# Cross-attention and mixture of experts on one core: the second normalisation's statistics move from VectorE to ScalarE, and the tail's steps change order

## The chip, the cores and the metric

The kernel runs on one core of one Trainium2 chip. A core has a matrix engine (TensorE, in the profile PE, its weight loads PEld), VectorE (DVE), ScalarE (ACT), GpSimd (POOL) and SyncE (SP, which here issues DMAs). Each engine runs its own list of instructions in order and waits on semaphores. The metric is the device time of one execution in microseconds; lower is better.

## The reference

Two batches of 512 tokens with 128 features, 1024 tokens in all; 16 attention heads of 8 features over 77 context rows per batch; 8 experts with 512 hidden units, two experts per token, at most 512 tokens for each expert.

```python
x = x + cross_attention(layernorm(x), ctx)       # softmax over 77 keys, then Wo
xn = layernorm(x)                                # the second normalisation
logits = xn @ Wg                                 # 8 experts
idx1, idx2 = the two best experts; w1, w2 = their softmax gates, scaled to sum to 1
xe[e, position of the token in e] = xn           # tokens beyond the capacity are dropped
y[e] = gelu(xe[e] @ W1[e] + b1[e]) @ W2[e] + b2[e]
out = x + w1 * y[idx1, pos1] + w2 * y[idx2, pos2]
```

`layernorm` is `(x - mean) / sqrt(var + 1e-5)` along the 128 features, without learned factors.

## The kernel before

Work is cut into 8 token tiles of 128 rows (`TILES`), four to a batch. Everything is written out by hand: for each engine a list of steps, and a semaphore for each dependence.

**The attention loop** runs over k = 0 to 11 on every engine, as a software pipeline. In turn k, TensorE makes the scores of tile k, transposes the shifted scores of tile k-1 in three pieces (`turns`), makes the weighted values of tile k-2 (`weigh`), projects tile k-3 with Wo (`project`), transposes the normalised rows of tile k-4 (`turn_x2`, line 1154) and multiplies them with Wg (`project_logits`). The order in one turn is: scores, pieces 0 and 1 of `turns`, `project_logits`, `turn_x2(k-4)`, `project(k-3)`, piece 2 of `turns`, `weigh(k-2)`. `turn_x2` waits until GpSimd has normalised the rows (`xn2_done`).

VectorE in turn k: `reciprocal` and `divide` of tile k-3 (after `weigh`), `maximum` of tile k's scores, `residual` of tile k-3 (line 793, waits for `project`; writes `X1`, the residual stream), `shift` of tile k (line 773: scores minus their maximum), `stats_of(k-3)` (line 798, one bn_stats of the 128x128 tile of `X1`), `low_x2(k-4)` (line 808), `moments_of(k-3)` (line 804, one bn_aggr to mean and variance).

ScalarE in turn k: `exps(k-1)` (three pieces, each after its piece of `turns`), then `high_x2(k-4)` (line 617, a copy after `turn_x2`).

GpSimd splits the experts' weights into a high and a low part (`split_w1`, `split_w2`) and puts `norm2(t)` between the splits: variance + eps (line 495), to the power -0.5 (line 496), and the normalised rows `xrow` (line 497). SyncE writes `xrow` to DRAM for the later gathers.

From turn 8 on no scores are left, and the first chunks of the experts are threaded into the drain by the tables `DRAIN_UP`, `DRAIN_HIDDEN`, `DRAIN_LOW` and `DRAIN_DOWN`: `up(n)` makes a hidden chunk on TensorE, `hidden(n)` on ScalarE is its Gelu (line 625, the first one behind a table load) and its high part (line 632), `low(n)` on VectorE its low part (line 815), `down(n)` the second matmul. `up(4)` waits for `low` of chunk 1 to be done. In turn 9 ScalarE's list is `hidden(0)`, `high_x2(5)`, `hidden(1)`; in turn 10 it is `hidden(2)`, `hidden(3)`, `high_x2(6)`, `hidden(4)`. In turn 10 VectorE's list begins with `low(1)`, then `reciprocal(7)` and `divide(7)`, which `project(7)` and, behind it on TensorE, `up(4)` follow.

**The experts.** 12 units of work (experts, or half of the tokens with an expert), each 4 chunks of 512 hidden columns times tokens; high and low parts make three matmuls of each product. Four of the experts gather their tokens (`fetch_rows`) and scatter their results to DRAM (`send_rows`, GpSimd); the others add theirs straight into `X1` with their gates (`combine`, line 991).

**The tail.** When the last scatter has landed, SyncE loads the scattered results back in four pieces, `mixed[c]` for choice c = 0, 1 and each half of the tokens (512 rows). GpSimd multiplies choice 0 with its gates (line 556, four instructions a half), ScalarE choice 1 (line 686, four a half). VectorE's `add_mixed(h)` adds both to `X1` (lines 1001 and 1005, one instruction of 128x512 each). The last unit's results belong to the second half: ScalarE copies them out of PSUM in two pieces after both of its gatings (line 693), TensorE transposes them (line 1316), and `combine_last` (line 1017, four instructions of 128x128) adds them after the second `add_mixed`. The output leaves in three transfers: the first half of the tokens, then two quarters.

Of the kernel before, what the change touches and what calls it, by code (L numbers as in the profile page):

```python
# [5 lines left out]
BATCH, SEQ, EMB = 2, 512, 128  # L6
# [8 lines left out]
P = 128  # L15
# [61 lines left out]
def xattn_moe(nc, x, par_a, par_b, bias_o, w1, w2, const, out):  # L77
# [8 lines left out]
    with ctx:  # L86
        def sb(name, shape, dt=f32):
            return ctx.enter_context(nc.sbuf_tensor(name, shape, dt))

        def sems(names):  # L90
            return [ctx.enter_context(nc.semaphore(n)) for n in names.split()]
# [9 lines left out]
        def B(name):  # L101
            return pb[:, col_b[name][0]:col_b[name][1]]

        def C(name):
# [27 lines left out]
        probs = sb("probs", [P, 2, WIDTH])  # L132
        rec = sb("rec", [P, 2, P])
        attnT = sb("attnT", [P, 2, P])
        stats2 = sb("stats2", [P, 2, 6])
        mv2 = sb("mv2", [P, 2, 2])
        ln2 = sb("ln2", [P, 2, 2])
        xrow = sb("xrow", [P, TILES, EMB])
        small_i = sb("small_i", [P, P], mybir.dt.int32)
# [78 lines left out]
            "scored max_done shift_done turned exp_done")  # L218
        weighted, rec_done, attn_done, projected, x1_done = sems(
            "weighted rec_done attn_done projected x1_done")  # L220
        stats2_done, moments2_done, xn2_done, xn2_turned, x2_hi_done, x2_done = sems(
            "stats2_done moments2_done xn2_done xn2_turned x2_hi_done x2_done")
        logits_done, logits_shifted, tanh_done, root_done, squared = sems(
            "logits_done logits_shifted tanh_done root_done squared")
        masks_done, placed, spots_done, chunks_done, parts_done, inverted, rows_done = sems(
# [8 lines left out]
        xe_loaded = sems(" ".join(f"xe_loaded{i}" for i in range(SPARSE)))  # L234
        xe_turned, xe_hi_done, xe_done, y_out, y_turned, y_used = sems(
            "xe_turned xe_hi_done xe_done y_out y_turned y_used")
        mixed_gated, mixed_pool_gated, mixed_first, mixed_added, out_ready, stored = sems(
            "mixed_gated mixed_pool_gated mixed_first mixed_added out_ready stored")
        mixed_done = sems(" ".join(f"mixed_done{i}" for i in range(SPARSE)))
        mixed_loaded = [sems("mixed_loaded00 mixed_loaded01"), sems("mixed_loaded10 mixed_loaded11")]  # L240

# [155 lines left out]
        def _(pool):  # L397
            chain = [0]

            def link(ins):  # L400

                chain[0] += 1
                ins.then_inc(pool_chain, 1)
                pool.wait_ge(pool_chain, chain[0])
# [86 lines left out]
            def norm2(t):  # L491

                p = t % 2
                pool.wait_ge(moments2_done, t + 1)
                link(nc.gpsimd.tensor_scalar(ln2[:, p, 0:1], mv2[:, p, 1:2], LN_EPS, None, ALU.add))
                link(nc.gpsimd.tensor_tensor(ln2[:, p, 1:2], ln2[:, p, 0:1], neg_half[:, 0:1], ALU.pow))
                nc.gpsimd.tensor_scalar(xrow[:, t, :], X1[:, t, :], mv2[:, p, 0:1], ln2[:, p, 1:2],  # L497
                                        ALU.subtract, ALU.mult).then_inc(xn2_done, 1)

            for e in range(2):  # L500
                split_w1(e)
# [60 lines left out]
        def _(act):  # L562
# [52 lines left out]
            def high_x2(t):  # L615
                act.wait_ge(xn2_turned, t + 1)
                nc.scalar.activation(x2_hi[:, t * P:(t + 1) * P], turned_x2, ACT.Copy)\
                    .then_inc(x2_hi_done, 1)

            def hidden(n):  # L620

                m, c, r = n // HCH, n % HCH, n % RING
                act.wait_ge(up_done, n + 1)
                at = expert_of(m) * HCH + c
                nc.scalar.activation(score[:, r, :], score[:, r, :], ACT.Gelu,  # L625
                                     bias=B("b1")[:, at:at + 1]).then_inc(gelu_done, 1)
                if by_dve(n):
                    return
                act.wait_ge(gelu_done, n + 1)
                if n >= RING:  # L630
                    act.wait_ge(down_done, n - (RING - 1))
                nc.scalar.activation(h_hi[:, r, :], score[:, r, :], ACT.Copy).then_inc(h_hi_done, 1)  # L632
# [17 lines left out]
            for k in range(TILES + 4):  # L650
                if 0 <= k - 1 < TILES:
                    exps(k - 1)
                if k == 1:
                    copy_norm(2)
                    act.wait_ge(ld_pb, 16)
                if k == 2:
                    high_q(2)

                for j in DRAIN_HIDDEN.get((k, FIRST), []):
                    hidden(j)  # L660
                if 0 <= k - 4 < TILES:
                    high_x2(k - 4)
                for j in DRAIN_HIDDEN.get((k, LAST), []):
                    hidden(j)
            act.wait_ge(mixed_emptied, 16 * TOP_K * HALVES)
            copy_out(0)
            for n in range(drained(DRAIN_HIDDEN), STEPS):
# [11 lines left out]
                    copy_out(COPY_OUT_AT[n])  # L679
                if n in XE_HIGH_AT:  # L680
                    high_xe(XE_HIGH_AT[n])
            act.wait_ge(gates_done, 1)
            for h in range(HALVES):
                act.wait_ge(mixed_loaded[1][h], 16)
                for t in range(h * HT, (h + 1) * HT):
                    last = nc.scalar.activation(mixed[:, 1, t, :], mixed[:, 1, t, :], ACT.Copy,
                                                scale=gate_of[:, 1, t:t + 1])
                last.then_inc(mixed_gated, 1)
            act.wait_ge(down_done, STEPS)
            act.wait_ge(y_turned, UNITS - Y_RING)  # L690
            for a in range(0, HALF, PIECE):
                m, e = UNITS - 1, expert_of(UNITS - 1)
                nc.scalar.activation(y_sb[:, m % Y_RING, a:a + PIECE], y_bank[m % 2][:, a:a + PIECE], ACT.Identity,
                                     bias=B("b2")[:, e:e + 1]).then_inc(y_out, 1)


        @block.vector
        def _(dve):
# [94 lines left out]
                nc.vector.tensor_tensor(X1[:, t, :], projection, Xb[:, t, :], ALU.add)\  # L793
                    .then_inc(x1_done, 1)

            def stats_of(t):
                dve.wait_ge(x1_done, t + 1)
                nc.vector.bn_stats(stats2[:, t % 2, :], X1[:, t, :]).then_inc(stats2_done, 1)

            def moments_of(t):  # L800
                dve.wait_ge(stats2_done, t + 1)
                if t >= 2:
                    dve.wait_ge(xn2_done, t - 1)
                nc.vector.bn_aggr(mv2[:, t % 2, :], stats2[:, t % 2, :]).then_inc(moments2_done, 1)

            def low_x2(t):
                dve.wait_ge(x2_hi_done, t + 1)
                nc.vector.tensor_tensor(x2_lo[:, t * P:(t + 1) * P], turned_x2,
# [9 lines left out]
            for k in range(TILES + 4):  # L818
                for j in DRAIN_LOW.get((k, FIRST), []):
                    low(j % RING, h_hi_done, j + 1)  # L820
                if 0 <= k - 3 < TILES:
                    reciprocal(k - 3)
                    divide(k - 3)
                for j in DRAIN_LOW.get((k, MIDDLE), []):
                    low(j % RING, h_hi_done, j + 1)
                if k < TILES:
                    maximum(k)
                if 0 <= k - 3 < TILES:
                    residual(k - 3)
                if k < TILES:  # L830
                    if k == 0:
                        low_q(1)
                    shift(k)
                if 0 <= k - 3 < TILES:
                    stats_of(k - 3)
                if 0 <= k - 4 < TILES:
                    low_x2(k - 4)
                if 0 <= k - 3 < TILES:
                    moments_of(k - 3)
                if k == 0:  # L840
                    values(0)
                    dve.wait_ge(ld_bo, 16)
                    dve.wait_ge(bias_projected, 1)
                    nc.vector.tensor_tensor(bias_all[:], bias_bank, bo_all[:], ALU.add).then_inc(bias_summed, 1)
                if k == 1:
                    values(1)
                if k == 2:
                    low_q(2)
                for j in DRAIN_LOW.get((k, LAST), []):
                    low(j % RING, h_hi_done, j + 1)  # L850
# [142 lines left out]
                        op0=ALU.mult, op1=ALU.add)  # L993
                last.then_inc(y_used, 1)

            def add_mixed(h):

                tt = slice(h * HT, (h + 1) * HT)
                dve.wait_ge(y_used, UNITS - 1)
                dve.wait_ge(mixed_pool_gated, h + 1)  # L1000
                nc.vector.tensor_tensor(X1[:, tt, :], X1[:, tt, :], mixed[:, 0, tt, :], ALU.add)\
                    .then_inc(mixed_first, 1)
                dve.wait_ge(mixed_first, h + 1)
                dve.wait_ge(mixed_gated, h + 1)
                nc.vector.tensor_tensor(X1[:, tt, :], X1[:, tt, :], mixed[:, 1, tt, :], ALU.add)\
                    .then_inc((out_ready, mixed_added)[h], 1)

            def combine_last():

                m = UNITS - 1  # L1010
                dve.wait_ge(mixed_added, 1)
                turned_y = [b.rearrange("p (t e) -> p t e", e=EMB) for b in (y_turn_bank, xe_bank)]
                for j in range(HT):
                    t = half_of(m) * HT + j
                    at = t * EXPERTS + expert_of(m)
                    dve.wait_ge(y_turned, m + 1 + j // 2)
                    last = nc.vector.scalar_tensor_tensor(
                        out=X1[:, t, :], in0=turned_y[j // 2][:, j % 2, :], scalar=gate[:, at:at + 1],
                        in1=X1[:, t, :], op0=ALU.mult, op1=ALU.add)
                    if j % 2 == 1:  # L1020
                        last.then_inc(out_ready, 1)

            routing = {CHOICE_AT: [shift_logits, first_choice], SECOND_AT: [second_choice_a, second_choice_b],
                       SPOTS_AT: [spots_of_choices], CHUNKS_AT: [chunks_of_choices], MODS_AT: [mods_of_choices], ROOT_AT: [root_of_exp],
# [1 line left out]
            for n in range(drained(DRAIN_LOW), STEPS):  # L1026
# [12 lines left out]
                    combine(COMBINE_AT[n])  # L1039
                if n in XE_LOW_AT:  # L1040
                    low_xe(XE_LOW_AT[n])
            for h in range(HALVES):
                add_mixed(h)
            combine_last()


        @block.tensor
# [311 lines left out]
```

## Time and profile before

| | us |
|---|---|
| three runs, median (lowest to highest) | 142.57 (141.6 to 143.04) |
| the profiled execution | 142.29 |
| its span from first to last instruction | 140.5 |
| TensorE busy in the span | 123.9 (88%) |
| VectorE busy | 106.2 (76%) |
| ScalarE busy | 91.3 (65%) |
| GpSimd busy | 94.6 (67%) |

The granted clock of TensorE was 0.988 of full speed on the mean. The profile takes one execution; its times count from the start of the span. "Idle before" is time that an engine sat waiting ahead of an instruction, with what ended the wait. Busy time of VectorE, ScalarE and GpSimd counts overlapping neighbours once.

### The profile page before, as it was taken

Reading aid. Unit: us, or ns where it says so; the run is one execution under the profiler, and the core shown is the slowest. Engines: PE = TensorE matmul, PEld = TensorE weight load, DVE = VectorE, ACT = ScalarE, POOL = GpSimd, SP = SyncE. Lnnn points to the kernel's source line nnn. Section 1 sums busy time; section 2 is a strip of 40 time slices with the busy share of each in tenths; the row PEclk is TensorE's granted clock in tenths of the full one; section 3 lists DMA queues with packets and bytes.
Section 4 is the critical chain, followed back from the end, with each engine's and each line's share of the span. In section 5 each row is a group of like instructions: output and inputs, shape, how many; then the busy total and the mean of one; then the engine's idle time right before and its main releaser. Section 6 shows DMA issues by size and latency. Waiting matters only on the chain.

```text
span 140.5 us, 2961 instructions
## 1 busy us (share of the span) xinstructions
PE 123.9 (88%) x1053; PEld 96.3 (69%) x1053; DVE 106.2 (76%) x228; ACT 91.3 (65%) x170; POOL 94.6 (67%) x138
## 2 busy tenths in 40 slices
PE   5977778759999998999999999999999999999920
PEld 2345647648877876887767878888888888888610
DVE  1569786987999936855899897878766766668863
ACT  4255425432534359749994985999989889797750
POOL 7747989986877784873000877778998777771450
PEclk9999999999999999999999999999999999999995
DMA  4898002452333233106000122334500110001822
GB/s 108 245 301 249 7 7 75 149 153 74 101 94 93 60 101 112 37 5 180 6 0 0 37 37 51 61 41 48 30 0 19 38 36 21 8 9 51 248 75 75
DMA packets 15789, 10.69 MB, mean 76 GB/s; under 512 B 1456, under 2 KB 14384, under 8 KB 15776
## 3 DMA queue, kind: packets, MB, share of 16 engines
q1 hardware_dynamic: 14464, 8.67, 21.0%
q0 software_dynamic: 1024, 1.49, 6.8%
q10 hardware_dynamic: 288, 0.37, 1.0%
q8 instruction: 8, 0.13, 0.4%
q14 instruction: 5, 0.04, 0.1%
HBM read 7.39 MB, written 3.74 MB: 79 GB/s over the span
## 4 chain that ended last, share of the span: by engine, by line
PE 37%; POOL 22%; DVE 16%; issue 8%; DMA 3%; ACT 1%; POOLq 1%; DVEq 0%; SPq 0%
PE score L1054 5%; PE score L1056 5%; PE score L1055 5%; PE bank L1056 5%; PE bank L1055 5%; PE bank L1054 5%; POOL w_lo L482 5%; POOL mixed_rows L543 4%; DVE shifted L773 3%; PE bank L1293 3%; POOL xrow L497 2%; POOL w_hi L479 2%; POOL shifted L556 2%; DMA shifted<-mixed_rows 2%; DVE mx L762 2%
## 5 line engine op out<-in xcount | busy, mean ns | idle before, releaser
L815 DVE TENSOR_TENSOR h_lo<-score,h_hi 128x512 fp32r<-128x512 f32 x48 | 32.7, 686 | 11.1 <-ACT h_hi L632 10.8
L625 ACT ACTIVATE score<-score,pb 128x512 f32<-128x512 f32 x48 | 31.7, 661 | 7.2 <-PE score L1056 6.1
L611 ACT ACTIVATE probs<-bank 128x512 f32<-128x512 f32 x24 | 13.5, 596 | 23.6 <-PE bank L1125 23.6
L632 ACT ACTIVATE h_hi<-score 128x512 fp32r<-128x512 f32 x42 | 25.1, 598 | 1.3
L482 POOL TENSOR_TENSOR w_lo<-w_raw,w_hi 128x512 fp32r<-128x512 f32 x16 | 20.5, 1283 | 1.3
L1054 PE MATMUL bank<-h_hi,w_lo 128*128 128x512 f32 x48 | 19.2, 400 | 0.2 <-DVE h_lo L815 0.2
L543 POOL DMA_INDIRECT mixed_rows<-xn,row_of x16 | 15.9, 991 | 4.9 <-issue 4.6
L1056 PE MATMUL bank<-h_hi,w_hi 128*128 128x512 f32 x48 | 18.9, 394 | 0.0
L1055 PE MATMUL bank<-h_lo,w_hi 128*128 128x512 f32 x48 | 18.8, 391 | 0.0
L523 POOL DMA_INDIRECT X<-x_rows,row_of x8 | 8.4, 1051 | 14.9 <-DVE row_of L945 12.8
L1125 PE MATMUL bank<-cst,shifted 128*128 128x128 f32 x96 | 13.5, 277 | 0.7 <-ACT probs L611 0.7
L1054 PE MATMUL score<-x_hi,w_lo 128*128 128x512 f32 x32 | 13.9, 435 | 0.0
L1125 PEld LDWEIGHTS bank<-cst,shifted 128*128 128x128 f32 x96 | 10.6, 141 | 3.0 <-issue 2.8
L1056 PE MATMUL score<-x_hi,w_hi 128*128 128x512 f32 x32 | 12.6, 395 | 0.0
L1055 PE MATMUL score<-x_lo,w_hi 128*128 128x512 f32 x32 | 12.6, 395 | 0.0
L762 DVE TENSOR_REDUCE mx<-score 128x16 f32<-128x1232 f32 x8 | 11.5, 1432 | 0.4 <-PE score L1113 0.4
L773 DVE TENSOR_TENSOR shifted<-score,mx 128x1232 f32<-128x1232 f32 x8 | 11.5, 1432 | 0.1
L1054 PEld LDWEIGHTS bank<-h_hi,w_lo 128*128 128x128 f32 x48 | 9.0, 188 | 2.8 <-DVE h_lo L815 0.6
L1056 PEld LDWEIGHTS bank<-h_hi,w_hi 128*128 128x128 f32 x48 | 9.0, 188 | 2.1
L1055 PEld LDWEIGHTS bank<-h_lo,w_hi 128*128 128x128 f32 x48 | 9.0, 188 | 1.9
L479 POOL TENSOR_SCALAR w_hi<-w_raw 128x512 fp32r<-128x512 f32 x16 | 9.9, 621 | 0.6
L523 POOL DMA_INDIRECT Xb<-x_rows,row_of x8 | 8.1, 1010 | 2.4 <-issue 2.4
(165 smaller groups left out, 259.8 us busy)
## 6 DMA issues: line engine op xcount, KB each, us to landing
w_raw<-in_w SPq DMA_DIRECT2D x16, 256.0 KB, 2.7
x_rows<-xrow SPq DMA_DIRECT2D x17, 64.0 KB, 1.6
mixed_rows<-y_sb SPq DMA_DIRECT2D x4, 256.0 KB, 5.2
shifted<-mixed_rows SPq DMA_DIRECT2D x4, 256.0 KB, 3.7
X<-in_x SPq DMA_DIRECT2D x2, 256.0 KB, 4.1
mixed_rows<-xn,row_of POOLq DMA_INDIRECT x16, 2.1
out<-X SPq DMA_DIRECT2D x1, 256.0 KB, 2.3
out<-X SPq DMA_DIRECT2D x2, 128.0 KB, 1.8
```

The source lines that it names most:

```text
L482: nc.gpsimd.tensor_tensor(lo[:, e, :], raw[:, u, :], hi[:, e, :].bitcast(f32), ALU.subtract).then_inc(signal, 1)
L523: nc.gpsimd.indirect_dma_start(xe[i][:, j, :], None, x_rows, bass.IndirectOffsetOnAxis(ap=row_of[:, j, i:i + 1], axis=0), bounds_check=ROW ...
L543: nc.gpsimd.indirect_dma_start(mixed_rows, bass.IndirectOffsetOnAxis(ap=row_of[:, j, i:i + 1], axis=0), y_row[:, i % 2, j, :], None, bound ...
L625: nc.scalar.activation(score[:, r, :], score[:, r, :], ACT.Gelu, bias=B("b1")[:, at:at + 1]).then_inc(gelu_done, 1)
L632: nc.scalar.activation(h_hi[:, r, :], score[:, r, :], ACT.Copy).then_inc(h_hi_done, 1)
L762: nc.vector.tensor_reduce(mx[:, t % 2, :].rearrange("p (g h) -> p g h", g=GROUPS), pair_view(score[:, :, 0:GCOLS]), AX.X, ALU.max).then_in ...
L773: nc.vector.tensor_tensor(o, pair_view(score[:, :, 0:GCOLS]), bc(m.unsqueeze(3), [P, GROUPS, GH, KEYS]), ALU.subtract)\
L815: nc.vector.tensor_tensor(h_lo[:, r, :], score[:, r, :], h_hi[:, r, :].bitcast(f32), ALU.subtract).then_inc(h_done, 1)
L1054: mm(o, w_lo, m_hi, start=start, stop=False)
L1055: mm(o, w_hi, m_lo, start=False, stop=False)
L1056: return mm(o, w_hi, m_hi, start=False, stop=stop)
L1125: last = turn(turned_bank[u % 2][:, (c - c0) * P:(c - c0 + 1) * P], shifted[:, t % 2, c * P:(c + 1) * P], ident)
```

## The change

The mean and the squared deviations of the second normalisation are made by ScalarE from `X1`: a copy with a row sum, a scaling of the sum to minus the mean, and a square of `X1` minus the mean with a row sum. The step stands in ScalarE's list behind `high_x2` and ahead of the later hidden chunks of the same turn. VectorE's `stats_of` and `moments_of` go. GpSimd's first step divides the sum by 128 and adds eps in one instruction.

In the tail ScalarE copies the last unit's results between its two gatings. VectorE adds the first half's mixed results, then the last unit's results, then the second half's mixed results; the last of these adds is cut in two pieces of 128x256, each of which releases one output transfer.

```diff
@@ def norm2(t):  (GpSimd)
-                pool.wait_ge(moments2_done, t + 1)
-                link(nc.gpsimd.tensor_scalar(ln2[:, p, 0:1], mv2[:, p, 1:2], LN_EPS, None, ALU.add))
+                pool.wait_ge(square2_done, t + 1)
+                link(nc.gpsimd.tensor_scalar(ln2[:, p, 0:1], square2[:, p:p + 1], 1.0 / EMB, LN_EPS, ALU.mult, ALU.add))
                 link(nc.gpsimd.tensor_tensor(ln2[:, p, 1:2], ln2[:, p, 0:1], neg_half[:, 0:1], ALU.pow))
-                nc.gpsimd.tensor_scalar(xrow[:, t, :], X1[:, t, :], mv2[:, p, 0:1], ln2[:, p, 1:2],
-                                        ALU.subtract, ALU.mult).then_inc(xn2_done, 1)
+                nc.gpsimd.tensor_scalar(xrow[:, t, :], X1[:, t, :], neg_mean2[:, p:p + 1], ln2[:, p, 1:2],
+                                        ALU.add, ALU.mult).then_inc(xn2_done, 1)
@@ ScalarE
+            def moments_of(t):
+                p = t % 2
+                act.wait_ge(x1_done, t + 1)
+                if t >= 1:
+                    act.wait_ge(square2_done, t)
+                nc.scalar.activation(x1_copy[:], X1[:, t, :], ACT.Copy, accum_out=sum2[:, p:p + 1])\
+                    .then_inc(sum2_done, 1)
+                act.wait_ge(sum2_done, t + 1)
+                if t >= 2:
+                    act.wait_ge(xn2_done, t - 1)
+                nc.scalar.activation(neg_mean2[:, p:p + 1], sum2[:, p:p + 1], ACT.Copy, scale=-1.0 / EMB)\
+                    .then_inc(mean2_done, 1)
+                act.wait_ge(mean2_done, t + 1)
+                nc.scalar.activation(x1_copy[:], X1[:, t, :], ACT.Square, bias=neg_mean2[:, p:p + 1],
+                                     accum_out=square2[:, p:p + 1]).then_inc(square2_done, 1)
...
                 if 0 <= k - 4 < TILES:
                     high_x2(k - 4)
+                if 0 <= k - 3 < TILES:
+                    moments_of(k - 3)
                 for j in DRAIN_HIDDEN.get((k, LAST), []):
                     hidden(j)
...
             act.wait_ge(gates_done, 1)
-            for h in range(HALVES):
-                (gate half h of choice 1)
+            gate_second(0)
             act.wait_ge(down_done, STEPS)
             (copy the last unit's results, two pieces)
+            gate_second(1)
@@ VectorE, attention loop
-                if 0 <= k - 3 < TILES:
-                    stats_of(k - 3)
                 if 0 <= k - 4 < TILES:
                     low_x2(k - 4)
-                if 0 <= k - 3 < TILES:
-                    moments_of(k - 3)
@@ VectorE, tail
-            for h in range(HALVES):
-                add_mixed(h)
+            add_first_half()
             combine_last()
+            add_second_half()
...
+            def add_second_half():
+                dve.wait_ge(y_used, UNITS)
+                dve.wait_ge(mixed_pool_gated, 2)
+                nc.vector.tensor_tensor(X1[:, HT:TILES, :], X1[:, HT:TILES, :], mixed[:, 0, HT:TILES, :], ALU.add)\
+                    .then_inc(mixed_first, 1)
+                dve.wait_ge(mixed_first, 2)
+                dve.wait_ge(mixed_gated, 2)
+                for a, b in OUT_TILES[1:]:
+                    nc.vector.tensor_tensor(X1[:, a:b, :], X1[:, a:b, :], mixed[:, 1, a:b, :], ALU.add)\
+                        .then_inc(out_ready, 1)
```

## Rows read from the trace of the kernel before

**Rows 1.** Page, part 4: the chain that ended last, its shares by engine

```profile
PE 37%; POOL 22%; DVE 16%; issue 8%; DMA 3%; ACT 1%; POOLq 1%; DVEq 0%; SPq 0%
```

**Rows 2.** Windows by stage: busy us (instructions) per engine, clock, DMA

```profile
41.60:46.30 4.70, 4.39 (x81) 3.74 (x79) 4.65 (x10) 1.85 (x4) 3.56 (x6) 1.00 0.28 84
...
76.00:115.00 39.00, 38.92 (x195) 31.96 (x194) 30.63 (x70) 33.66 (x57) 30.95 (x31) 1.00 0.24 36
```

**Rows 3.** Timeline of one turn of the attention loop: start us, us, engine, line

```profile
41.05 0.33 PE L1154 MATMUL bank<-cst,xrow 128*128 128x128 f32 x1 [0.30 <-POOL xrow L497]
...
41.64 0.29 DVE L793 TENSOR_TENSOR X<-bank,Xb 128x128 f32<-128x128 f32 x1
...
42.57 0.27 ACT L617 ACTIVATE x_hi<-bank 128x128 fp32r<-128x128 f32 x1
...
43.20 0.28 DVE L798 BATCH_NORM_STATS2 stats<-X 128x6 f32<-128x128 f32 x1
...
43.59 0.17 DVE L804 BATCH_NORM_AGGREGATE mv<-stats 128x2 f32<-128x6 f32 x1
...
45.70 0.33 PE L1154 MATMUL bank<-cst,xrow 128*128 128x128 f32 x1 [0.31 <-POOL xrow L497]
```

**Rows 4.** ScalarE's groups: count | busy us, mean ns of one | idle before

```profile
L686 ACT ACTIVATE shifted<-shifted,gate_of 128x128 f32<-128x128 f32 x8 | 2.6, 390 | 1.2 <-DMA shifted<-mixed_rows 1.2
...
L625 ACT ACT_TABLE_LOAD x1 | 1.3, 1283 | 0.0
...
L601 ACT ACTIVATE bv_rep<-pa 128x128 f32<-128x128 f32 x1 | 0.3, 297 | 0.0
...
L591 ACT ACTIVATE table<-neg_half 128x1 f32<-128x1 f32 x1 | 0.2, 203 | 0.0
```

**Rows 5.** Timeline, ScalarE, two squares that depend on each other

```profile
77.74 0.25 ACT L675 ACTIVATE r_c<-r_c 128x64 f32<-128x64 f32 x1
78.02 0.26 ACT L677 ACTIVATE r_c<-r_c 128x64 f32<-128x64 f32 x1
```

**Rows 6.** Chain of waits ahead of the first turn_x2: start us, us, what

```profile
28.43 1.27 POOL w_lo L482
```

**Rows 7.** Timeline of the loop's last turn and the drain

```profile
50.34 0.33 PE L1154 MATMUL bank<-cst,xrow 128*128 128x128 f32 x1
...
54.49 0.33 PE L1154 MATMUL bank<-cst,xrow 128*128 128x128 f32 x1 [0.47 <-POOL xrow L497]
...
55.03 0.66 ACT L625 ACTIVATE score<-score,pb 128x512 f32<-128x512 f32 x1
...
57.26 0.96 DVE L779 RECIPROCAL rec<-bank 128x128 f32<-128x128 f32 x1
...
59.21 0.48 PE L1054 MATMUL score<-x_hi,w_lo 128*128 128x512 f32 x1
```

**Rows 8.** Timeline of the tail

```profile
131.06 1.41 POOL L556 TENSOR_SCALAR shifted<-shifted,gate_of 128x128 f32<-128x128 f32 x4 [4.17 <-DMA shifted<-mixed_rows]
...
132.88 0.40 PE L1056 MATMUL bank<-h_hi,w_hi 128*128 128x512 f32 x1
...
133.19 2.37 POOL L556 TENSOR_SCALAR shifted<-shifted,gate_of 128x128 f32<-128x128 f32 x4 [0.71 <-DMA shifted<-mixed_rows]
133.90 1.28 ACT L686 ACTIVATE shifted<-shifted,gate_of 128x128 f32<-128x128 f32 x4 [0.79 <-DMA shifted<-mixed_rows]
133.94 0.69 DVE L1005 TENSOR_TENSOR X<-X,shifted 128x512 f32<-128x512 f32 x1
...
135.08 0.81 ACT L693 ACTIVATE y_sb<-bank,pb 128x256 f32<-128x256 f32 x2
...
135.59 0.80 PE L1316 MATMUL bank<-cst,y_sb 128*128 128x128 f32 x4 [2.31 <-ACT y_sb L693]
135.66 0.69 DVE L1001 TENSOR_TENSOR X<-X,shifted 128x512 f32<-128x512 f32 x1 [1.03 <-POOL shifted L556]
...
137.11 1.13 DVE L1017 SCALAR_TENSOR_TENSOR X<-bank,gate,X 128x128 f32<-128x128 f32 x4
```

More of the change, by code:

```diff
@@ L134, in xattn_moe @@
         attnT = sb("attnT", [P, 2, P])
-        stats2 = sb("stats2", [P, 2, 6])
-        mv2 = sb("mv2", [P, 2, 2])
+        sum2 = sb("sum2", [P, 2])
+        neg_mean2 = sb("neg_mean2", [P, 2])
+        square2 = sb("square2", [P, 2])
+        x1_copy = sb("x1_copy", [P, EMB])
         ln2 = sb("ln2", [P, 2, 2])
@@ L220, in xattn_moe @@
             "weighted rec_done attn_done projected x1_done")
-        stats2_done, moments2_done, xn2_done, xn2_turned, x2_hi_done, x2_done = sems(
-            "stats2_done moments2_done xn2_done xn2_turned x2_hi_done x2_done")
+        sum2_done, mean2_done, square2_done, xn2_done, xn2_turned, x2_hi_done, x2_done = sems(
+            "sum2_done mean2_done square2_done xn2_done xn2_turned x2_hi_done x2_done")
         logits_done, logits_shifted, tanh_done, root_done, squared = sems(
@@ L236, in xattn_moe @@
             "xe_turned xe_hi_done xe_done y_out y_turned y_used")
-        mixed_gated, mixed_pool_gated, mixed_first, mixed_added, out_ready, stored = sems(
-            "mixed_gated mixed_pool_gated mixed_first mixed_added out_ready stored")
+        mixed_gated, mixed_pool_gated, mixed_first, out_ready, stored = sems(
+            "mixed_gated mixed_pool_gated mixed_first out_ready stored")
         mixed_done = sems(" ".join(f"mixed_done{i}" for i in range(SPARSE)))
@@ L681, in _, with gate_second @@
                     high_xe(XE_HIGH_AT[n])
-            act.wait_ge(gates_done, 1)
-            for h in range(HALVES):
+            def gate_second(h):
                 act.wait_ge(mixed_loaded[1][h], 16)
@@ L688, in _ @@
                 last.then_inc(mixed_gated, 1)
+            act.wait_ge(gates_done, 1)
+            gate_second(0)
             act.wait_ge(down_done, STEPS)
@@ L794, in residual @@
                     .then_inc(x1_done, 1)
[L796 to L804, printed above, removed]
             def low_x2(t):
@@ L994, in combine, with add_first_half @@
                 last.then_inc(y_used, 1)
-            def add_mixed(h):
-                tt = slice(h * HT, (h + 1) * HT)
+            def add_first_half():
                 dve.wait_ge(y_used, UNITS - 1)
-                dve.wait_ge(mixed_pool_gated, h + 1)
-                nc.vector.tensor_tensor(X1[:, tt, :], X1[:, tt, :], mixed[:, 0, tt, :], ALU.add)\
+                dve.wait_ge(mixed_pool_gated, 1)
+                nc.vector.tensor_tensor(X1[:, 0:HT, :], X1[:, 0:HT, :], mixed[:, 0, 0:HT, :], ALU.add)\
                     .then_inc(mixed_first, 1)
[L1003 to L1006, printed above, removed]
+                dve.wait_ge(mixed_first, 1)
+                dve.wait_ge(mixed_gated, 1)
+                nc.vector.tensor_tensor(X1[:, 0:HT, :], X1[:, 0:HT, :], mixed[:, 1, 0:HT, :], ALU.add)\
+                    .then_inc(out_ready, 1)
             def combine_last():
                 m = UNITS - 1
-                dve.wait_ge(mixed_added, 1)
                 turned_y = [b.rearrange("p (t e) -> p t e", e=EMB) for b in (y_turn_bank, xe_bank)]
@@ L1019, in combine_last @@
                         in1=X1[:, t, :], op0=ALU.mult, op1=ALU.add)
-                    if j % 2 == 1:
-                        last.then_inc(out_ready, 1)
+                last.then_inc(y_used, 1)
+            def add_second_half():
[7 more added lines that the diff above has]
+                    nc.vector.tensor_tensor(X1[:, a:b, :], X1[:, a:b, :], mixed[:, 1, a:b, :], ALU.add)\
+                        .then_inc(out_ready, 1)
             routing = {CHOICE_AT: [shift_logits, first_choice], SECOND_AT: [second_choice_a, second_choice_b],
```

## The prediction

> **What bounds the kernel now.** I read the chain of waits first. Summed by engine [rows 1] it names no single owner: TensorE has 37% of the span, GpSimd 22%, VectorE 16%. So I cut the span into stages. From 76 to 115 us TensorE is busy for 38.92 of 39 us [rows 2]; a microsecond lost ahead of that stretch comes out at the end again, unless TensorE had idle time to swallow it. The change touches two places: the attention loop and its drain ahead of that stretch, and the tail behind it.
>
> In the loop one turn per token tile takes 4.65 us, from one transpose of the normalised rows (`turn_x2`, line 1154) at 41.05 to the next at 45.70 [rows 3]. I call its start T. VectorE is busy for 4.65 of 4.70 us there [rows 2], and it is tempting to call it the bound. But `residual` (line 793) starts 0.59 us after `turn_x2` at 41.64, and `project`, which releases it, stands behind `turn_x2` on TensorE; the distance is the same in the turns on either side. So the residual waits for TensorE, and what closes the loop is: turn_x2, 0.59 to the residual, 2.12 on to the end of the statistics (43.76, with the subtraction of the scores' maximum in between), 1.94 for GpSimd's three steps and the hop to the next turn_x2. That sums to 4.65. VectorE is nearly tied with this loop. The question is therefore not what VectorE gets rid of but when the statistics are ready after T.
>
> **Part A, statistics on ScalarE.** It removes per tile one bn_stats and one bn_aggr from VectorE: 0.28 and 0.17 long; less the 0.08 by which each overlaps its neighbour, 0.29 of VectorE's queue. It adds three ScalarE instructions, each waiting for the one before: a copy of 128x128 that sums, a 128x1 scaling, a 128x128 square that sums. They are queued behind `exps` and `high_x2`, and `exps`' third piece needs a transpose that TensorE makes after `project`; `high_x2` starts at 42.57, T+1.52 [rows 3]. It is 0.27 long and ScalarE's next instruction can start about 0.18 later (four gatings of 0.39 take 1.28 in all, so neighbours overlap by 0.09 [rows 4, 8]): T+1.70. The residual is done at T+0.88, so it is the queue that delays them, not the data.
>
> Their price, M: copy 0.30 (as line 601), scaling 0.20 (as line 591), square with one per-partition operand 0.39 (as line 686) [rows 4], and 0.03 at each of two handovers (the first square of [rows 5] ends 0.03 before the second starts). That is 0.95 without the sums. No row shows an instruction that sums along its row. From below the sum costs nothing; from above as much as another 128x128 instruction, 0.30; a gain from it is excluded, as the element work stays. I take 0.20 each, the row of the 128x1 instruction, since what is to be written out is one column. M is then 1.35 (0.95 to 1.55).
>
> The new loop is 1.70 + M + 1.94 = 4.99 us (4.59 to 5.19): the three steps on GpSimd keep their number and forms. Against 4.65 that is +0.34 a turn (-0.06 to +0.54). The first turn_x2 does not move: GpSimd reaches its first normalisation only behind its own weight splits (line 482) [rows 6]. Four turns from there to the fifth: +1.4 (-0.2 to +2.2).
>
> The turn after, 50.34 to 54.49, is only 4.15 now, as no scores are left to be shifted ahead of the statistics [rows 7]. In the new order it is 4.99 like the rest: +0.84 (0.44 to 1.04).
>
> Then the drain. ScalarE's queue there mixes the statistics with the first hidden chunks. `hidden(1)` starts 0.54 us after the sixth turn_x2 now (55.03 [rows 7]). It will stand behind the statistics of tile 6, which wait for that tile's residual: 0.59 + 0.29 + 0.05 + M = 2.28 after turn_x2. Gelu and the high part (0.69 + 0.60) end at 3.57; VectorE's `low(1)` starts at 3.60, and the last `reciprocal`, queued behind it, at 4.20 (2.77 now). Reciprocal 0.96, division 0.29, `project` 0.22 before the next matmul and three hops of some 0.04 put `up(4)` at about 5.75 instead of 4.72 (59.21): +1.0 (0.6 to 1.2). Here the added wait holds more than its own work. Behind it TensorE is saturated and I see no place that gives the time back.
>
> Part A is +3.2 us (+0.8 to +4.4). The 0.29 us that VectorE is spared come to nothing, as its work now ends before the statistics do. The table load ahead of the first Gelu comes after tile 5's statistics; it stays one load, and `hidden(0)`'s result is wanted only later.
>
> **Part B, the tail** [rows 8]. TensorE's last matmul ends at 133.28. ScalarE gates the second half first (133.90, 1.28 for four) and copies the last results at 135.08; after the change it copies at about 133.31. From the start of the copies to the last transpose it is 135.59 + 0.80 - 135.08 = 1.31, so all four tiles are ready at 134.62. VectorE ends the first half's two adds at 134.63 as now, then runs the four combining steps from 134.66 (1.13, to 135.79) while it now idles for 1.03 us waiting for GpSimd's gating, which ends at 135.56. The whole-half add follows at 135.82 (0.69, to 136.51), then two adds of half that width. No row has that width: between 0.29 (128x128, line 793) and 0.69 I put 0.42 each, 0.33 for the first as its queue share, to about 137.30. Now the last step ends at 137.11 + 1.13 = 138.24. Gain 0.94; the two output transfers keep their distance, so 0.9 reaches the end. The second gating on ScalarE ends near 135.3, ahead of the add that wants it at 136.5. What is at risk is GpSimd's gating: its first four take 1.41 us, its second four 2.37 while VectorE adds beside it. Were the combining steps to slow it as those adds do, up to another 0.96 would go, and the gain with it: 0 to 1.0.
>
> A rule speaks to that risk. The Trainium skill, "SBUF — State Buffer", section "SBUF: two separate sides", says that VectorE and GpSimd lock a port pair against each other when a VectorE instruction has two SBUF inputs; the row with 2.37 agrees. By it the combining steps, whose one tensor comes from PSUM, leave GpSimd alone and the 0.9 stands; against it the sum would be up to 0.9 higher.
>
> **Sum.** The profiled execution took 142.29 us (span 140.5, 1.8 around it), inside the 141.6 to 143.04 of the three runs. 142.29 + 3.2 - 0.9 = 144.6.
>
> **Rivals.** (1) *The sums cost next to nothing* (M near 0.95): A is +0.8, B -0.9, the time 142.2, no change. It decides below about 0.1 us a sum. No row speaks against it but that a result has to be written somewhere.
> (2) *Faster: VectorE is the bound after all.* If the residual is released by the preceding maximum rather than by `project`, 0.29 us fall out of each of five turns, 1.45 in all, and the tail's 0.9: 139.9. For it: VectorE is almost without gaps. Against it: the constant 0.59 after turn_x2; and even then 1.70 + M + 1.94 must be no more than 4.36, which needs M at 0.72 against 0.95 from rows. It decides if the new turns come out below 4.4 us.
> (3) *Table loads.* Squares now run between exponentials. The trace has a Square beside Gelu's table without a load [rows 5], but none beside Exp's. If Exp's table lacks it, a load of 1.28 [rows 4] falls into M in five turns at least: 6.4 more, 151. The Trainium skill, "ScalarE: Activation LUTs", section "Table sets: the hidden batching unit", tells to batch functions by set, since each change of set costs a load; the two loads of this whole trace, one at Exp and one at Gelu, agree.
> (4) *The tail gives nothing*: 145.5, within the forecast's own spread.
>
> **Chances.** Forecast, with (4) inside it, 0.66, its own range 143.3 to 146.2; (1) 0.22; (2) 0.08; (3) 0.03. The range runs from (1) to the top of A with most of the tail's gain: 142.0 to 146.2. About 1% is what a measurement of this kernel can tell from no change, 1.4 us, so some of the lower forecast counts as same: faster 0.08, same 0.25, slower 0.67.
>
> **What would show it.** Turns of turn_x2 near 5.0 us from the second on, the statistics ready at T+3.05 instead of T+2.71; a sixth turn as long as the others; hidden(1) behind the statistics; VectorE idle ahead of the residual; the last VectorE add some 0.9 nearer to GpSimd's last gating. I am wrong if the three instructions take 0.95 us or less, if VectorE has no idle time in the loop, or if TensorE closes the lost time before 76 us.

## The result and the profile after

The change made the kernel faster by about half a per cent: 141.96 us (20 runs, 141.35 to 142.58) against 142.66 us (20 runs), a ratio of 0.9943, 95% interval 0.9929 to 0.9958. That is -0.8 us with the interval from -0.6 to -1.0. The forecast of 144.6 us has the wrong sign, and the time lies just below the range of 142.0 to 146.2 us.

The profiled execution took 142.34 us, its span 140.5 like the one of before. Its inputs landed later: the first `high_q` on ScalarE ran at 10.06 us instead of 9.09. So I compare distances inside the stages, not times from the start.

The chain of waits of the changed kernel, by engine, against [rows 1]:

```profile
PE 53%; DVE 14%; POOL 12%; ACT 5%; issue 4%; DVEq 0%; ACTq 0%
```

GpSimd has gone from 22% to 12%. That is the first hint: the change was to relieve VectorE, which went only from 16% to 14%, and it was GpSimd that left much of the chain. One turn of the attention loop, from the timeline (start us, duration us, engine, line), against [rows 3]; line 1174 is `turn_x2`, 818 the residual, 619 `high_x2`, 628 to 636 the new statistics, 497 and 499 GpSimd's first and last step. ACTIVATION_READ_ACCUMULATOR is the read of a row sum:

```profile
41.05 0.33 PE L1174 MATMUL bank<-cst,xrow 128*128 128x128 f32 x1
...
41.85 0.28 DVE L818 TENSOR_TENSOR X<-bank,Xb 128x128 f32<-128x128 f32 x1
...
42.57 0.27 ACT L619 ACTIVATE x_hi<-bank 128x128 fp32r<-128x128 f32 x1
42.73 0.31 ACT L628 ACTIVATE x_copy<-X 128x128 f32<-128x128 f32 x1
...
42.93 0.20 ACT L628 ACTIVATION_READ_ACCUMULATOR x_copy<-X 128x1 f32 x1
...
43.17 0.20 ACT L633 ACTIVATE neg_mean<-sum 128x1 f32<-128x1 f32 x1
...
43.40 0.40 ACT L636 ACTIVATE x_copy<-X,neg_mean 128x128 f32<-128x128 f32 x1
...
43.71 0.19 ACT L636 ACTIVATION_READ_ACCUMULATOR x_copy<-X,neg_mean 128x1 f32 x1
43.77 0.96 DVE L804 RECIPROCAL rec<-bank 128x128 f32<-128x128 f32 x1
...
43.98 0.19 POOL L497 TENSOR_SCALAR ln<-square 128x1 f32<-128x1 f32 x1 [0.92 <-ACT x_copy L636]
...
44.91 0.45 POOL L499 TENSOR_SCALAR xrow<-X,neg_mean,ln 128x128 f32<-128x128 f32 x1
...
45.45 0.33 PE L1174 MATMUL bank<-cst,xrow 128*128 128x128 f32 x1
```

With T = 41.05: `high_x2` at T+1.52, as forecast, the statistics from T+1.68 to T+2.85, so M is 1.17 (forecast 1.35; M is the time of ScalarE's three steps). But from there to the next `turn_x2` it is 1.55 us, not 1.94. The turn is 4.40 instead of the forecast 4.99. GpSimd's groups tell why. In the changed kernel (count | busy us, mean ns of one | idle us before):

```profile
L499 POOL TENSOR_SCALAR xrow<-X,neg_mean,ln 128x128 f32<-128x128 f32 x8 | 3.6, 447 | 0.9
L497 POOL TENSOR_SCALAR ln<-square 128x1 f32<-128x1 f32 x8 | 1.5, 191 | 9.1 <-ACT x_copy L636 9.1
```

and in the kernel before:

```profile
L497 POOL TENSOR_SCALAR xrow<-X,mv,ln 128x128 f32<-128x128 f32 x8 | 6.5, 807 | 0.9
...
L495 POOL TENSOR_SCALAR ln<-mv 128x1 f32<-128x1 f32 x8 | 1.9, 232 | 5.7 <-DVE mv L804 5.7
L445 POOL TENSOR_SCALAR xn<-X,neg_mean,rstd 128x128 f32<-128x128 f32 x4 | 1.7, 444 | 0.1
```

The same instruction on the same shape takes 807 ns when it subtracts the mean and 447 when it adds minus the mean: 0.36 of the 0.39 us. The price stood in the trace of before: line 445, the first normalisation of the second batch, adds `neg_mean` in 444 ns. I had not looked at it.

Here is where `turn_x2` stands in each kernel run, as distances in us (from the starts in the timelines). The first four are the loop, the next one leads to the sixth `turn_x2`, the last two are the drain:

```
kernel              four turns of the loop    sixth  drain       ratio to before, interval
before              4.64 4.64 4.65 4.64       4.15   4.47 4.16
changed             4.35 4.36 4.40 4.62       4.31   4.47 5.13   0.9943  0.9929-0.9958
stats_only          4.67 4.47 4.47 4.62       4.31   4.47 5.14   0.9988  0.9964-1.0011
tail_only           4.65 4.64 4.65 4.65       4.14   4.47 4.16   0.9929  0.9900-0.9957
after_subtract      4.72 4.72 4.73 4.73       4.73   4.47 4.91   1.0046  1.0028-1.0064
before_add          4.28 4.52 4.54 4.60       3.73   4.47 4.91   0.9968  0.9948-0.9988
after_dead_stats    4.36 4.36 4.52 4.70       4.30   4.48 5.11   0.9956  0.9933-0.9980
hybrid6             4.35 4.36 4.40 4.61       4.30   4.48 4.16   0.9846  0.9820-0.9873
hybrid5             4.35 4.36 4.39 4.62       3.71   4.50 4.15   0.9827  0.9794-0.9860
hybrid5m            4.35 4.37 4.39 4.62       3.46   4.76 4.15   0.9854  0.9810-0.9900
```

The loop's start and the drain of the changed kernel, against [rows 6, 7]; line 644 at 56.59 is the Gelu of `hidden(1)`, 804 the last `reciprocal`, 1074 at 60.07 is `up(4)`:

```profile
29.43 1.28 POOL L484 TENSOR_TENSOR w_lo<-w_raw,w_hi 128x512 fp32r<-128x512 f32 x1
...
32.34 0.30 PE L1174 MATMUL bank<-cst,xrow 128*128 128x128 f32 x1 [1.19 <-POOL xrow L499]
...
50.07 0.27 PE L1174 MATMUL bank<-cst,xrow 128*128 128x128 f32 x1
...
52.87 1.28 ACT L644 ACT_TABLE_LOAD   x1
...
54.38 0.33 PE L1174 MATMUL bank<-cst,xrow 128*128 128x128 f32 x1 [0.68 <-POOL xrow L499]
...
56.59 0.64 ACT L644 ACTIVATE score<-score,pb 128x512 f32<-128x512 f32 x1
...
58.50 0.95 DVE L804 RECIPROCAL rec<-bank 128x128 f32<-128x128 f32 x1
...
60.07 0.48 PE L1074 MATMUL score<-x_hi,w_lo 128*128 128x512 f32 x1
```

The first `turn_x2` comes 1.63 us after the weight split ahead of it, 2.07 in before: GpSimd's faster steps shorten that too. The loss in the drain is there as forecast. The tail, against [rows 8]:

```profile
133.77 0.40 PE L1076 MATMUL bank<-h_hi,w_hi 128*128 128x512 f32 x1
...
134.20 0.84 ACT L717 ACTIVATE y_sb<-bank,pb 128x256 f32<-128x256 f32 x2 [0.22 <-PE bank L1076]
134.26 2.21 POOL L558 TENSOR_SCALAR shifted<-shifted,gate_of 128x128 f32<-128x128 f32 x4 [0.89 <-DMA shifted<-mixed_rows]
...
134.73 0.80 PE L1336 MATMUL bank<-cst,y_sb 128*128 128x128 f32 x4 [0.56 <-ACT y_sb L717]
...
134.98 1.28 ACT L707 ACTIVATE shifted<-shifted,gate_of 128x128 f32<-128x128 f32 x4
...
135.46 1.11 DVE L1026 SCALAR_TENSOR_TENSOR X<-bank,gate,X 128x128 f32<-128x128 f32 x4
...
135.75 0.71 POOL L558 TENSOR_SCALAR shifted<-shifted,gate_of 128x128 f32<-128x128 f32 x2
...
136.61 0.69 DVE L1035 TENSOR_TENSOR X<-X,shifted 128x512 f32<-128x512 f32 x1
137.33 0.76 DVE L1040 TENSOR_TENSOR X<-X,shifted 128x256 f32<-128x256 f32 x2
```

From TensorE's last matmul (134.17) to VectorE's last step (138.09) it is 3.92 us; before it was 138.24 - 133.28 = 4.96. The line 558 at 135.75 comes from a shorter window and is the last two of the four gatings above it. They run beside the combining steps and take 0.36 each, as the first half's four do (1.41 for four in before, [rows 8]). The first two, beside VectorE's two adds, take 0.74 and 0.80.

### The profile page after: what moved, and what is told of

Read it like the earlier page. It is cut to its first block, busy times and chain, and to the rows that moved or that the text cites. A ratio compares the mean times of both kernels' runs of the same rounds, so it can differ in the third digit from the quotient of the medians.

```text
span 140.5 us, 2992 instructions
## 1 busy us (share of the span) xinstructions
PE 124.1 (88%) x1053; PEld 96.5 (69%) x1053; DVE 104.1 (74%) x213; ACT 99.2 (71%) x210; POOL 91.0 (65%) x138
## 4 chain that ended last, share of the span: by engine, by line
PE 53%; DVE 14%; POOL 12%; ACT 5%; issue 4%; DVEq 0%; ACTq 0%
PE score L1074 7%; PE score L1076 6%; PE score L1075 6%; PE bank L1076 6%; PE bank L1075 6%; PE bank L1074 6%; POOL w_lo L484 5%; PE bank L1161 4%; PE bank L1313 3%; PE bank L1145 2%; POOL w_hi L481 2%; DVE rec L804 2%; POOL Xb L458 2%; DVE mx L787 2%; DVE h_lo L830 2%
```

## The experiments

Two theories. **G**: what decided the loop is the form of GpSimd's normalising step, in the loop that `turn_x2` closes. **R**: VectorE was the bound and the 0.29 us a turn that it lost made the gain. The kernels are named as in the table. The first four were timed beside the kernel before on one chip, the other four beside it on another, and each ratio is to before on the same chip. The edits are shown shortened.

**stats_only** is the changed kernel with the tail of before.

```diff
-            add_first_half()
-            combine_last()
-            add_second_half()
+            for h in range(HALVES):
+                add_mixed(h)
+            combine_last()
```

> The changed kernel with the tail of before: ScalarE makes the statistics, GpSimd adds minus the mean, but the last unit's results are added last. Theory G (the form of GpSimd's step decided): turns of the loop near 4.45 us instead of 4.65, the turn after them 4.3 instead of 4.15, the last turn_x2 some 1.0 us later after the one before it than in before; the three sum to +0.3 us, ratio to before 1.000 to 1.004. Rival R (VectorE's 0.29 us a turn did it): the loop gives 1.4 us and the ratio is 0.990. By the recorded prediction it would be 3.2 us slower, 1.022.

Measured 0.9988, 0.9964 to 1.0011: no difference that can be told (-0.5 to +0.2 us); only the lower end of G's 1.000 to 1.004 lies inside the interval. The recorded forecast for this part, +3.2 us, is out, and R's 0.990 too. So the gain of the whole change comes from the tail.

In its profiled execution the first turn is 4.67, not 4.35 as in the changed kernel. Two residuals of its timeline, the first and the second, tell why:

```profile
28.20 0.28 DVE L814 TENSOR_TENSOR X<-bank,Xb 128x128 f32<-128x128 f32 x1
...
32.67 0.28 DVE L814 TENSOR_TENSOR X<-bank,Xb 128x128 f32<-128x128 f32 x1
```

They stand 4.47 apart without idle time, where in the changed kernel it is 5.24 with 0.70 idle. The weight split ahead of the first normalisation ends at 29.95 here, 1.75 after the first residual starts, and in the changed kernel at 30.71, 3.05 after it. So in this execution VectorE, not GpSimd, was last from the first turn on. What shifted the two engines against each other is not shown.

**tail_only** is before with the changed tail.

```diff
-            for h in range(HALVES):
-                add_mixed(h)
-            combine_last()
+            add_first_half()
+            combine_last()
+            add_second_half()
```

> Before with the changed tail alone. Both theories: the last VectorE step 0.9 to 1.0 us nearer to TensorE's last matmul, ratio 0.993 to 0.994. If the tail gave nothing (GpSimd's gating slowed by the combining steps) it would be 1.000.

Measured 0.9929, 0.9900 to 0.9957, which is -1.0 us. The tail alone is worth what the whole change is. It is tested as one: ScalarE's order, VectorE's order and the cut of the last add were not tried singly.

**after_subtract** lets GpSimd subtract again, with the statistics on ScalarE.

```diff
-  activation(neg_mean2, sum2, ACT.Copy, scale=-1.0 / EMB)
+  activation(neg_mean2, sum2, ACT.Copy, scale=1.0 / EMB)
-  activation(x1_copy, X1, ACT.Square, bias=neg_mean2, accum_out=square2)
+  activation(x1_copy, X1, ACT.Square, bias=neg_mean2, scale=-1.0, accum_out=square2)
-  gpsimd.tensor_scalar(xrow, X1, neg_mean2, ln2, ALU.add, ALU.mult)
+  gpsimd.tensor_scalar(xrow, X1, neg_mean2, ln2, ALU.subtract, ALU.mult)
```

> The changed kernel, but ScalarE leaves plus the mean (and squares mean minus x), and GpSimd subtracts it as before did. Same count of instructions on every engine. Theory G: GpSimd's step is 0.81 us again instead of 0.45, turns of the loop near 4.8 us, 0.36 in each of five turns, so +1.8 us on the changed kernel: ratio to before 1.007 to 1.010, slower. Rival R: VectorE's relief counts and GpSimd's step is hidden, ratio 0.994 to 0.996 as the changed kernel.

Measured 1.0046, 1.0028 to 1.0064: slower than before, and by 1.5 us slower than the changed kernel (0.0103 of 142.64). The counts on each engine are equal; only the operator and the signs on ScalarE that go with it differ. A turn of its timeline, T at 41.69:

```profile
41.69 0.33 PE L1174 MATMUL bank<-cst,xrow 128*128 128x128 f32 x1 [0.39 <-POOL xrow L499]
...
42.28 0.29 DVE L818 TENSOR_TENSOR X<-bank,Xb 128x128 f32<-128x128 f32 x1 [0.17 <-PE bank L1168]
...
44.34 0.19 ACT L636 ACTIVATION_READ_ACCUMULATOR x_copy<-X,neg_mean 128x1 f32 x1
...
45.57 0.80 POOL L499 TENSOR_SCALAR xrow<-X,neg_mean,ln 128x128 f32<-128x128 f32 x1
...
46.42 0.33 PE L1174 MATMUL bank<-cst,xrow 128*128 128x128 f32 x1 [0.39 <-POOL xrow L499]
```

The residual is again at T+0.59, with VectorE idle for 0.17 us ahead of it, released by `project`; TensorE waits 0.39 for GpSimd. VectorE has its 0.29 us less in this kernel, and it only waits longer. R has fallen. The turn is 4.73, not 4.8, and the cost 1.5, not 1.8 us or more: the time is a little below what I had expected.

**before_add** changes the operator alone, in the schedule of before.

```diff
+  # ScalarE, behind high_x2(k-4): minus_mean(k-3)
+  activation(neg_mean2, mv2[mean], ACT.Copy, scale=-1.0)
-  gpsimd.tensor_scalar(xrow, X1, mv2[mean], ln2, ALU.subtract, ALU.mult)
+  gpsimd.tensor_scalar(xrow, X1, neg_mean2, ln2, ALU.add, ALU.mult)
```

> Before with VectorE's statistics kept; ScalarE makes minus the mean (one 128x1 instruction beside GpSimd's eps and power steps) and GpSimd adds it. Theory G: the loop through GpSimd shrinks from 4.65 to 4.3, so VectorE's own queue becomes the bound at some 4.55; the turn behind the loop falls by up to 0.36: -0.4 to -0.8 us, ratio 0.994 to 0.997. Rival R: VectorE was the bound all along, the loop stays at 4.65 and only the turn behind it gains: 0.998 to 1.000.

Measured 0.9968, 0.9948 to 0.9988, as G expected; R's 0.998 to 1.000 overlaps the interval's end, but R held that the loop would stay at 4.65. The first turn falls to 4.28, the size of the loop without its 0.36; then VectorE's queue sets 4.5:

```profile
31.51 0.30 PE L1167 MATMUL bank<-cst,xrow 128*128 128x128 f32 x1 [1.23 <-POOL xrow L499]
...
35.79 0.33 PE L1167 MATMUL bank<-cst,xrow 128*128 128x128 f32 x1
...
41.16 0.28 DVE L806 TENSOR_TENSOR X<-bank,Xb 128x128 f32<-128x128 f32 x1
...
43.19 0.93 DVE L792 RECIPROCAL rec<-bank 128x128 f32<-128x128 f32 x1
...
45.71 0.28 DVE L806 TENSOR_TENSOR X<-bank,Xb 128x128 f32<-128x128 f32 x1
```

Residual to residual is 4.55 with no idle time. The last turn of the drain is 4.91 here too; ScalarE's new step for tile 6 stands ahead of `hidden(1)` as in the changed kernel, and `hidden(1)` starts 1.98 us after the sixth `turn_x2` (0.54 in before), but I have not tried that by itself.

**after_dead_stats** gives VectorE its work back, unread.

```diff
+                if 0 <= k - 3 < TILES:
+                    stats_of(k - 3)          # bn_stats, result unused
                 if 0 <= k - 4 < TILES:
                     low_x2(k - 4)
+                if 0 <= k - 3 < TILES:
+                    dead_moments_of(k - 3)   # bn_aggr, result unused
```

> The changed kernel, with bn_stats and bn_aggr put back on VectorE at their old places; nobody reads their results. Theory G: 0.18 us of the 0.29 fits into the gap ahead of the reciprocal (it waits for the weighted values), so turns go from 4.47 to some 4.57 us and the kernel loses 0.3 to 0.6 us: ratio to before 0.996 to 0.998. Rival R (VectorE's relief made the gain): 0.29 in each of five turns comes back, +1.4 us, ratio 1.003 to 1.005.

Measured 0.9956, 0.9933 to 0.9980, against 0.9943 for the changed kernel. That is just below G's 0.996 to 0.998, which lies inside the interval, and clear of R's 1.003 to 1.005. In its timeline the residuals stand 4.54 apart (4.47 without the dead work):

```profile
39.11 0.17 DVE L829 BATCH_NORM_AGGREGATE mv<-stats 128x2 f32<-128x6 f32 x1
39.20 0.92 DVE L806 RECIPROCAL rec<-bank 128x128 f32<-128x128 f32 x1
...
41.71 0.28 DVE L820 TENSOR_TENSOR X<-bank,Xb 128x128 f32<-128x128 f32 x1
...
46.25 0.28 DVE L820 TENSOR_TENSOR X<-bank,Xb 128x128 f32<-128x128 f32 x1
```

So of VectorE's 0.29 us a turn, 0.07 was of use, and that with GpSimd's shorter step. Without the dead work `reciprocal` waits for the weighted values instead.

**hybrid6, hybrid5, hybrid5m** take ScalarE's statistics out of the drain. The last two tiles (or three) use VectorE's bn_stats and bn_aggr, placed right behind the residual, and GpSimd subtracts for them; `hybrid5m` also adds minus the mean for tile 5.

```diff
+        ON_ACT = 6                        # 5 in hybrid5 and hybrid5m
-                if 0 <= k - 3 < TILES:
+                if 0 <= k - 3 < ON_ACT:
                     moments_of(k - 3)     # ScalarE
+                if ON_ACT <= k - 3 < TILES:
+                    stats_of(k - 3)       # VectorE, ahead of low_x2
+                    aggregate(k - 3)
```

> The changed kernel, but the last two tiles (6 and 7), whose statistics stand ahead of hidden chunks in ScalarE's list, have theirs on VectorE by bn_stats and bn_aggr, and GpSimd subtracts for these two. If the drain's loss is ScalarE's list (hidden(1) behind tile 6's statistics), the last turn_x2 comes 4.2 us after the one before it instead of 5.1, and 0.9 us come back: ratio to before 0.987 to 0.990. If that loss has another cause, ratio 0.994 as the changed kernel.

> As the one with two tiles on VectorE, but three: tile 5 too, whose statistics stand ahead of the table load. VectorE has gaps from turn 8 on, and its statistics come right behind the residual, so the sixth turn is 3.8 us instead of 4.3: 0.4 us more, ratio to before 0.984 to 0.988. If GpSimd's weight split is last there, no more than with two tiles.

> As the one with three tiles on VectorE, but for tile 5 ScalarE makes minus the mean and GpSimd adds it (0.45 instead of 0.81). If GpSimd's chain is last in the sixth turn, it is 3.5 to 3.7 us and 0.2 us more come off: ratio to before 0.983 to 0.987; if TensorE's own work is last there, the same as with three tiles.

Measured 0.9846 (0.9820 to 0.9873), 0.9827 (0.9794 to 0.9860) and 0.9854 (0.9810 to 0.9900). The first two came out a little faster than expected (0.987 to 0.990 and 0.984 to 0.988), the third as expected. With two tiles moved the last turn is 4.16 again, as in before; the drain's loss was ScalarE's list. In `hybrid6`, `hidden(1)` (the Gelu at 54.44) starts 1.14 us after the sixth `turn_x2` instead of 2.21:

```profile
53.30 0.33 PE L1197 MATMUL bank<-cst,xrow 128*128 128x128 f32 x1 [0.68 <-POOL xrow L509]
...
54.44 0.67 ACT L654 ACTIVATE score<-score,pb 128x512 f32<-128x512 f32 x1
```

With three, in `hybrid5`, the turn that leads to the sixth `turn_x2` falls from 4.31 to 3.71:

```profile
49.34 0.27 PE L1197 MATMUL bank<-cst,xrow 128*128 128x128 f32 x1
...
50.52 0.18 DVE L839 BATCH_NORM_AGGREGATE mv<-stats 128x2 f32<-128x6 f32 x1
...
51.17 0.25 POOL L501 TENSOR_SCALAR ln<-mv 128x1 f32<-128x1 f32 x1
...
53.05 0.33 PE L1197 MATMUL bank<-cst,xrow 128*128 128x128 f32 x1
...
57.55 0.27 PE L1197 MATMUL bank<-cst,xrow 128*128 128x128 f32 x1
```

GpSimd starts 0.47 us after the statistics are ready: its own weight split, which ends at 51.09, is last there. In `hybrid5m` GpSimd's step for tile 5 is 0.36 shorter; that turn is 3.46, and the next one 4.76 instead of 4.50: given back. The times of the three lie within each other's intervals; `hybrid5`, 140.12 us, has the lowest median, and all three beat both kernels.

## Why the prediction was wrong

**The step that failed**: "the three steps on GpSimd keep their number and forms". Their number stayed. The form did not: the diff turned `ALU.subtract` into `ALU.add`, which I had read as bookkeeping for the sign, and for this instruction that is 0.36 us a tile, in the loop that binds. With that one term undone the attention loop loses: 4.72 to 4.73 a turn in after_subtract against 4.64, and the kernel is slower than before, by 0.7 us where 2.3 were forecast. So of the 3.1 us between the forecast and the measured time the operator is 1.5. "The first turn_x2 does not move" failed by the same step: it came 1.63 us after the weight split instead of 2.07, and with the subtraction again 2.00.

**The term that was mis-sized**: a sum along the row. I took 0.20; the reading of the accumulator is an instruction of 0.19 to 0.20 that starts some 0.10 before its own sum ends, so it adds 0.10. M is 1.17 instead of 1.35. With the operator undone a turn is 1.68 + 1.16 + 1.89 = 4.73 (after_subtract), where I had 1.70 + 1.35 + 1.94 = 4.99. Five turns of that make 1.3 us, most of what the operator leaves of the miss; the drain, 0.75 us there instead of 1.0, is the next. Rival (1) gave 142.2, close to the measured time, but it needs M near 0.95, and the kernel with M at 1.16 and the old operator is slower than before: its closeness is chance.

**What bound the loop** of before was read rightly: the residual's wait for `project`, behind a `turn_x2` that waits for GpSimd. In the changed kernel the bound moved to VectorE and the weighted values, at 4.47 between residuals, once GpSimd was faster; VectorE's idle time ahead of the residual, which the forecast wanted to see, came only in after_subtract (0.17). So rival (2) got its sign, not its reason: two of the four turns fell below 4.4, but before_add's first fell to 4.28 without VectorE's relief. Its own test, M at 0.72, counted GpSimd's 1.94 as fixed and failed with it.

**The drain** held: `hidden(1)` 2.21 us after the sixth turn_x2 (forecast 2.28), `reciprocal` at 4.12 (4.20), `up(4)` at 5.69 (5.75), 0.97 lost (1.0). **The sixth turn** was to lose 0.84, at 4.99, and lost 0.16, at 4.31. With subtract (after_subtract) it is 4.73: the operator makes 0.42 of the difference to 4.99, the mis-sized terms the other 0.26, of which M is 0.19. **The tail** gave 1.04 by the trace and 1.0 by tail_only; I had 0.94. GpSimd's gatings took 0.36 each beside the combining steps, which read one of their tensors from PSUM, and 0.74 and 0.80 beside adds with both in SBUF. The rule of the Trainium skill, "SBUF — State Buffer", section "SBUF: two separate sides", agrees with these rows. So rival (4) fell. **Table loads**, rival (3): the trace has two, as before, so squares ran beside Exp's table.

Summed for the changed kernel by the traces: loop -0.84, first turn_x2 -0.44, sixth turn +0.16, drain +0.97, tail -1.04, so -1.2 us; the runs say -0.6 to -1.0, so 0.2 us or more of the sum is unaccounted for. The same sum for hybrid6 is -2.2 (measured -2.2) and for hybrid5 -2.7 (-2.5).

## What to carry to other kernels

Cost every line of a diff, the one that only flips a sign too: look for a row with the new operator on that engine before calling a step unchanged. When a step moves to another engine's list, read what stands behind it there, turn by turn: here, with the operator unchanged, it cost 0.08 us a turn in the loop (4.72 to 4.73 against 4.64 to 4.65), and in the changed kernel 1 us in the drain, and giving the last tiles back was worth more than the change itself. An engine that is busy for 99% of a stage may still be waiting for another's loop; its relief of 0.29 us a turn was worth nothing while the loop through GpSimd was longer (after_subtract), and 0.07 once it was shorter.

## What the runs showed of the hardware that I had not expected

GpSimd's tensor_scalar on 128x128 float32 with two per-partition operands takes 797 to 816 ns as subtract and multiply and 444 to 450 ns as add and multiply, as the mean of each kernel here. On 128x1 an add alone took 232 ns and a multiply and add 191. A ScalarE instruction that sums along its row shows as two: the instruction itself (312 ns as a copy, against 297 without the sum) and a read of the accumulator (200 and 186 ns) that overlaps its end by 0.10 us.
